# Retrieval stage: eight load buffers instead of four, state sums issued earlier, output product moved behind the numerators' transposes, division moved ahead of the last sum

## What was changed

Every load buffer of the stage has eight slots instead of four; the load of a tile now waits for the tile eight before it, is issued ahead of the store, and the store of a tile comes seven rounds behind its load in the program of the queue. On TensorE the state sums (`add_states`) are issued ahead of the wait for ScalarE's copies of the products; the third fill of states comes before the values; the numerators' transposes (`turn_values`) come before the output product (`project`). On VectorE the states are kept after the first weighing instead of after the second, and the division comes before the finishing sum and the third weighing.

```diff
@@ -1720,6 +1720,7 @@
 
 
 RB = 4
+NL = 8
 PAIR = 2 * TILES
 STATES = [2 * (i % TILES) + 1 for i in range(PAIR)]
 FILLS = [-(-n // RB) for n in STATES]
@@ -1763,11 +1764,11 @@
         of2 = ph.sb("of2", [P, 2])
         of4 = ph.sb("of4", [P, 4])
         of8 = ph.sb("of8", [P, 8])
-        qkT = ph.sb("qkT", [P, 4, 4, P])
-        pk = ph.sb("pk", [P, 4, D])
-        vp = ph.sb("vp", [P, 4, H, VP])
-        gt = ph.sb("gt", [P, 4, W1])
-        xn = ph.sb("xn", [P, 4, D])
+        qkT = ph.sb("qkT", [P, NL, 4, P])
+        pk = ph.sb("pk", [P, NL, D])
+        vp = ph.sb("vp", [P, NL, H, VP])
+        gt = ph.sb("gt", [P, NL, W1])
+        xn = ph.sb("xn", [P, NL, D])
         qx = ph.sb("qx", [P, 2, 2, 2, P])
         asb = ph.sb("asb", [P, 2, 2, 8, P])
         st = ph.sb("st", [P, 2 * 2 * TILES, 2, 8, ONE])
@@ -1790,8 +1791,8 @@
 
         const_in = ph.sem("const_in")
         passed = ph.sem("passed")
-        sig = lambda name, unit=1: ph.event(name, unit, credit=5)
-        loaded = [sig(f"loaded{u}", 16 * 5) for u in range(4)]
+        sig = lambda name, unit=1: ph.event(name, unit, credit=NL)
+        loaded = [sig(f"loaded{u}", 16 * 5) for u in range(NL)]
         stored = [sig(f"stored{u}", 2 * 16) for u in range(2)]
         q_spread = sig("q_spread")
         acc_begun = sig("acc_begun")
...
@@ -1833,25 +1834,29 @@
                 sp.dma_start(dst, src).then_inc(const_in, 16)
             ph.give_credits(sp)
 
+            def load(t, k, i):
+                u = i % NL
+                sp.wait_ge(*s_done(t + 1 - NL))
+                for dst, src in ((qkT[:, u], qk_t[t].rearrange("p (c t) -> p c t", t=P)),
+                                 (pk[:, u], pk_d[t]),
+                                 (vp[:, u], v_d[t].rearrange("p (h d) -> p h d", d=VP)),
+                                 (gt[:, u], gates_d[t]), (xn[:, u], xn_d[t])):
+                    sp.dma_start(dst, src).then_inc(loaded[u].sem, 16)
+
+            def store(t, k, i):
+                sp.wait_ge(*s_done(t + 1))
+                for r in range(2):
+                    sp.dma_start(s1[t].rearrange("p (c r x) -> p r c x", c=2, r=2)[:, r],
+                                 so[:, i % 2].rearrange("p (r c x) -> p r c x", c=2, r=2)[:, r]) \
+                        .then_inc(stored[i % 2].sem, 16)
+
             def body(k, i):
-                if at := behind(k, i, 4):
-                    t, _, j = at
-                    sp.wait_ge(*s_done(t + 1))
-                    for r in range(2):
-                        sp.dma_start(s1[t].rearrange("p (c r x) -> p r c x", c=2, r=2)[:, r],
-                                     so[:, j % 2].rearrange("p (r c x) -> p r c x", c=2, r=2)[:, r]) \
-                            .then_inc(stored[j % 2].sem, 16)
                 if at := behind(k, i, 0):
-                    t, _, j = at
-                    u = j % 4
-                    sp.wait_ge(*s_done(t - 3))
-                    for dst, src in ((qkT[:, u], qk_t[t].rearrange("p (c t) -> p c t", t=P)),
-                                     (pk[:, u], pk_d[t]),
-                                     (vp[:, u], v_d[t].rearrange("p (h d) -> p h d", d=VP)),
-                                     (gt[:, u], gates_d[t]), (xn[:, u], xn_d[t])):
-                        sp.dma_start(dst, src).then_inc(loaded[u].sem, 16)
-
-            rounds_of(sp, body, 4)
+                    load(*at)
+                if at := behind(k, i, NL - 1):
+                    store(*at)
+
+            rounds_of(sp, body, NL - 1)
             for u in range(2):
                 sp.wait_ge(*stored[u](ALL // 2))
 
...
@@ -1986,24 +1991,25 @@
                     products(*new)
                 for f in range(min(fills - 1, 2)):
                     read_states(*old, f)
+                if newer:
+                    add_states(*newer)
                 if new:
                     pe.wait_ge(*a_copied(2 * new[0] + 2))
                 if done:
                     turn_on(*done)
-                if newer:
-                    add_states(*newer)
+                if fills == 4:
+                    read_states(*old, 2)
                 if old:
                     if done:
                         pe.wait_ge(*on_copied(done[0] + 1))
                     values(*old)
+                if old:
+                    turn_values(*old)
                 if done:
                     if newer:
                         pe.wait_ge(*s_kept(8 * newer[0] + 8))
                     project(*done)
-                if fills == 4:
-                    read_states(*old, 2)
                 if old:
-                    turn_values(*old)
                     read_states(*old, fills - 1)
 
             rounds_of(pe, body, 3)
...
@@ -2085,22 +2091,25 @@
                 ve.wait_ge(*projected(t + 1))
                 ve.wait_ge(*stored[i % 2](half(k, i)))
                 ve.wait_ge(*links(k, i, STATES[i]))
-                ve.scalar_tensor_tensor(out=so[:, i % 2], in0=p_w, scalar=gt[:, i % 4, 0:1], in1=acc[:, i % 4],
+                ve.scalar_tensor_tensor(out=so[:, i % 2], in0=p_w, scalar=gt[:, i % NL, 0:1], in1=acc[:, i % 4],
                                         op0=ALU.mult, op1=ALU.add).then_inc(s_done.sem, 1)
 
             def body(k, i):
                 newer, _, old, done = (behind(k, i, lag) for lag in range(4))
                 fills = FILLS[old[2]] if old else 0
-                for f in range(min(fills - 1, 2)):
-                    weigh(*old, f)
+                if fills > 1:
+                    weigh(*old, 0)
                 if newer:
                     keep_states(*newer)
+                if fills > 2:
+                    weigh(*old, 1)
+                if old:
+                    divide(*old)
                 if done:
                     finish(*done)
-                if fills == 4:
+                if fills > 3:
                     weigh(*old, 2)
                 if old:
-                    divide(*old)
                     weigh(*old, fills - 1)
 
             rounds_of(ve, body, 3)
```

More of the change, by code:

```diff
@@ L1816, in retrieve @@
         block = ph.block()
-        quarter = lambda k, i: k * (PAIR // 4) + i // 4
+        eighth = lambda k, i: k * (PAIR // NL) + i // NL
         half = lambda k, i: k * (PAIR // 2) + i // 2
@@ L1863, in spread @@
             def spread(t, k, i):
-                gp.wait_ge(*loaded[i % 4](quarter(k, i) + 1))
+                gp.wait_ge(*loaded[i % NL](eighth(k, i) + 1))
                 gp.wait_ge(*a_made(t - 1))
                 for m in range(2):
-                    ins = gp.tensor_tensor(qx[:, i % 2, :, m], qkT[:, i % 4, 0:2],
+                    ins = gp.tensor_tensor(qx[:, i % 2, :, m], qkT[:, i % NL, 0:2],
                                            of2[:, m:m + 1].unsqueeze(2).broadcast_to((P, 2, P)), ALU.mult)
@@ L1882, in begin @@
                 gp.tensor_tensor(acc[:, i % 4].rearrange("p (r c x) -> p r c x", r=2, c=2),
-                                 xn[:, i % 4].rearrange("p (c r x) -> p r c x", r=2, c=2),
-                                 gt[:, i % 4, 0:1].unsqueeze(2).unsqueeze(3).broadcast_to((P, 2, 2, SEG)),
+                                 xn[:, i % NL].rearrange("p (c r x) -> p r c x", r=2, c=2),
+                                 gt[:, i % NL, 0:1].unsqueeze(2).unsqueeze(3).broadcast_to((P, 2, 2, SEG)),
                                  ALU.mult).then_inc(acc_begun.sem, 1)
@@ L1920, in products @@
                         rows = slice(32 * r, 32 * r + 32)
-                        mm = pe.matmul(p_a[:, r, c], qkT[rows, i % 4, 2 + c], qx[rows, i % 2, c], start=True, stop=True)
+                        mm = pe.matmul(p_a[:, r, c], qkT[rows, i % NL, 2 + c], qx[rows, i % 2, c], start=True, stop=True)
                 mm.then_inc(a_made.sem, 1)
             def add_states(t, k, i):
-                pe.wait_ge(*loaded[i % 4](quarter(k, i) + 1))
+                pe.wait_ge(*loaded[i % NL](eighth(k, i) + 1))
                 pe.wait_ge(*a_copied(2 * t - 1))
@@ L1929, in add_states @@
                         rows = slice(seg * SEG, seg * SEG + SEG)
-                        mm = pe.matmul(p_s[:, seg, c], pk[rows, i % 4, c * P:c * P + P],
-                                       vp[rows, i % 4, 8 * c:8 * c + 8, 0:ONE], start=True, stop=True)
+                        mm = pe.matmul(p_s[:, seg, c], pk[rows, i % NL, c * P:c * P + P],
+                                       vp[rows, i % NL, 8 * c:8 * c + 8, 0:ONE], start=True, stop=True)
                 mm.then_inc(s_made.sem, 1)
@@ L1941, in read_states @@
                         rows = slice(SEG * r, SEG * r + SEG)
-                        mm = pe.matmul(p_r[:, bank_pair(i, f), r, c, 0:(n1 - n0) * SEG], qkT[rows, i % 4, c],
+                        mm = pe.matmul(p_r[:, bank_pair(i, f), r, c, 0:(n1 - n0) * SEG], qkT[rows, i % NL, c],
                                        st[rows, slot(i, n0):slot(i, n1), c, 4 * r:4 * r + 4, 0:DH], start=True, stop=True)
@@ L1949, in values @@
                     for h in range(4):
```

(6 more changed lines are left out.)

## The computation

```python
S_chunk = jnp.einsum('bnchk,bnchv->bnhkv', pkc, vc)
S_cum = jnp.cumsum(S_chunk, axis=1)          # state after each segment
S_excl = S_cum - S_chunk
inter = jnp.einsum('bnchk,bnhkv->bnchv', pqc, S_excl)
A = jnp.einsum('bnchk,bndhk->bnhcd', pqc, pkc) * tri
intra = jnp.einsum('bnhcd,bndhv->bnchv', A, vc)
...
attn_out = ((inter + intra) / denom[..., None]).reshape(B, T, D) @ Wo.T
x_out = x + attn_out
...
h_retrieved = jnp.einsum('btn,bthk,bnhkv->bthv', gates_cached, pq, boundary_states)
return gate_current * x_out + h_retrieved
```

## The kernel as it stood

| | before |
|---|---|
| time, median of three runs (lowest to highest) | 4630.83 us (4621.99 to 4639.01) |
| time of the profiled execution, its span | 4630.6 us, 4629.0 us |
| first and last start of the line that finishes a tile (L2088) | 3174.9 us, 3944.9 us |
| stretch from 3160 to 3945 us: TensorE busy, VectorE busy | 564.43 us, 427.13 us |
| the same stretch: ScalarE busy, GpSimd busy | 182.96 us, 287.76 us |

### Its profile

The page is one execution under the profiler, slowest core; times in us unless marked ns, Lnnn a source line. Parts: engine busy times, 40 slices in busy tenths (PEclk is TensorE's granted clock), DMA queues, the critical chain, the costliest instruction groups (busy, mean ns, idle before and its releaser), DMA issues. The chain is left out here.

```text
span 4629.0 us, 86177 instructions
## 1 busy us (share of the span) xinstructions
PE 3973.9 (86%) x26448; PEld 2795.4 (60%) x26448; DVE 2821.8 (61%) x5176; ACT 1891.8 (41%) x3625; POOL 1389.0 (30%) x1724
## 2 busy tenths in 40 slices
PE   8959999999788888789989989996677767699998
PEld 5534444444255565579978868874555555477776
DVE  7967878778344434245434446664545555588887
ACT  4527777777533323246411124442222222233333
POOL 5522222222113113100000012213333333477776
PEclk9969999999899998889999989997888888899999
DMA  6874445444222222132257734442222222111111
GB/s 220 283 155 86 85 85 93 83 86 81 70 84 80 91 73 90 46 108 102 82 183 237 229 109 144 144 138 84 77 73 74 78 77 68 55 54 54 52 52 52
DMA packets 399180, 476.59 MB, mean 103 GB/s; under 512 B 91793, under 2 KB 302353, under 8 KB 397906
## 3 DMA queue, kind: packets, MB, share of 16 engines
q1 hardware_dynamic: 396754, 464.82, 35.5%
q0 software_dynamic: 2176, 8.39, 0.6%
HBM read 269.60 MB, written 201.88 MB: 102 GB/s over the span
## 5 line engine op out<-in xcount | busy, mean ns | idle before, releaser
L706 ACT ACTIVATE at_pt<-at_st 128x512 f32<-128x512 f32 x1152 | 625.3, 596 | 216.4 <-PE at_st L621 202.2
L743 DVE TENSOR_REDUCE at_parts<-at_sm 128x8 f32<-128x1024 f32 x320 | 390.3, 1220 | 151.4 <-PE at_sm L604 98.2
L573 POOL TENSOR_SCALAR_AFFINE_SELECT at_pt<-at_pt 128x256 f32<-128x256 f32 x512 | 199.5, 408 | 716.8 <-ACT at_pt L706 716.8
L621 PEld LDWEIGHTS at_st<-at_qs,at_ks 64*128 64x128 f32 x1536 | 134.7, 191 | 378.9 <-ACT at_pt L706 336.3
L621 PE MATMUL at_st<-at_qs,at_ks 64*128 64x512 f32 (+3 forms) x1536 | 294.2, 421 | 76.9 <-ACT at_pt L706 52.8
L741 DVE TENSOR_REDUCE at_parts<-at_sm 128x2 f32<-128x1024 f32 x256 | 312.4, 1220 | 32.1 <-PE at_sm L597 28.6
L897 POOL TENSOR_TENSOR di_lg<-di_lg,di_mb 128x1024 f32<-128x1024 f32 x64 | 166.0, 2631 | 544.9 <-ACT di_mb L1000 544.9
L638 PE MATMUL at_o<-at_pt,at_vs 128*32 128x512 f32 (+3 forms) x3072 | 327.1, 514 | 0.7 <-ACT at_nmt L695 0.4
L2071 DVE SCALAR_TENSOR_TENSOR rt_acc<-rt_p_r,rt_gt,rt_acc 128x256 f32<-128x256 f32 x512 | 247.2, 483 | 111.5 <-PE rt_p_r L1942 93.8
L597 PE MATMUL at_sm<-at_ks,at_qs 48*128 48x128 f32 (+3 forms) x2304 | 274.8, 327 | 42.6 <-DMA at_ks<-s_qk_parts 28.0
L2017 ACT ACTIVATE rt_asb<-rt_p_g 128x1024 f32<-128x1024 f32 x128 | 124.0, 1021 | 370.1 <-PE rt_p_g L1921 370.1
(11 more groups left out here) (232 smaller groups left out, 8502.9 us busy)
## 6 DMA issues: line engine op xcount, KB each, us to landing
s_qk_parts<-pr_part_t SPq DMA_DIRECT2D x64, 512.0 KB, 5.0
s_ec_t<-di_ect SPq DMA_DIRECT2D x64, 512.0 KB, 2.6
mx_ect<-s_ec_t SPq DMA_DIRECT2D x64, 512.0 KB, 3.6
at_qs<-s_qk_parts SPq DMA_DIRECT2D x192, 128.0 KB, 4.2
at_ks<-s_qk_parts SPq DMA_DIRECT2D x192, 128.0 KB, 6.6
s_o_t<-at_ot SPq DMA_DIRECT2D x64, 256.0 KB, 2.3
mx_ot<-s_o_t SPq DMA_DIRECT2D x64, 256.0 KB, 3.8
s_v<-pm_vp SPq DMA_DIRECT2D x64, 256.0 KB, 2.3
```

The source lines that it names most:

```text
L621: mm = pe.matmul(st[(2 * n + par) % 3][:, at:at + w], ks[u][half(par, 64), r, j * P:j * P + P], qs[u][half(par, 64), r, q0:q0 + w], start= ...
L706: ac.activation(pt[n % NP][:, par], st[(2 * n + par) % 3][:, :], ACT.Exp, scale=DH ** -0.5) \
L743: ve.tensor_reduce(to[:, :, at:at + 3 * step_of + 1:step_of], sm[m % 2][:, :, :].rearrange("p a (x n) -> p a x n", n=P), AX.X, ALU.max).th ...
```

## On the chip

The edit saved 3.6% of the run time.

The changed kernel takes 4464.18 us (median of four runs, 4453.61 to 4465.53) against 4626.41 us (four runs) for the kernel before. The ratio is 0.9641, with a 95% interval from 0.9614 to 0.9669: 162 us faster by the medians.

The account below looks back on a forecast made before the run. The prediction took TensorE, through its waits, to bound the retrieval stage: 180 us removed less 45 and 30 gave 105 us, with some 5 us for the clock 110 us; likeliest 4520 us, range 4470 to 4575 us.

Parts of the forecast that it names:

- the wait for the load: TensorE in the retrieval stage: eight buffers start loads some five rounds ahead, so its 95.5 us of idle time go.
- most of the wait for the kept states: TensorE ahead of the output product: put behind the transposes, it finds the states kept; most of 50.4 us goes.
- most of the one for the division: TensorE ahead of the products: the division runs under output product and last fill; most of 34.2 us goes.
- a copy by ScalarE that the output product had hidden: TensorE between values and their transposes: waits for ScalarE's 0.60 us copy, about 0.7 us with signal, 45 us over 64 tiles.
- tiles bound by VectorE: Tiles reading 13 or 15 states: VectorE needs about 11.5 us a round against 9 to 10 for small tiles; costs 30 us.
- The 180 us: TensorE's idle time in the retrieval stage: removed waits for loads, kept states and division, together 180 us.
- The 47.5 us for ScalarE's copies of the products: TensorE's wait ahead of the transposes for ScalarE's copies: 47.5 us stay, perhaps a little shorter.
- the clock may rise above 0.86, worth a little: TensorE's granted clock in the retrieval stage: may rise above 0.86 with shorter waits, some 5 us gained.
- The other side: VectorE waits for transposes with weighing left; its 93.8 us fill waits grow by TensorE's saving; about 4660 us, slower 0.03.

## Review

### Why the prediction was partly right

**The main cause.** The kernel before ran at the pace of a loop through its own loads. A load could start only when the tile four before it was finished, it landed 7.85 us later, and state sums, kept states and output product led in 5.19 us to the next finishing sum: 13.04 us in a round read from the trace, 12.2 us on average. TensorE waited for the load in 47 of the 63 rounds after the first. Eight buffers cut that loop; with them and the old order the kernel took 4579 us instead of 4631. They gave no more because VectorE's order was nearly as slow: eight sums of 0.48 us stood ahead of the states that the output product waits for. With the buffers and the states kept after the first weighing the kernel took 4503 us. With the earlier state sums, the third fill ahead of the values and the division ahead of the third weighing as well it took 4455 us, about as much as the whole change (4464 us). The new order without the buffers took 4823 us: the order alone loses about 190 us, and behind the buffers it gains about 115 us. The parts don't add up; the buffers decide what the order is worth. Of the stage's 163.1 us, 95.7 are idle time of TensorE and 67.4 are shorter matmuls at a higher clock.

**The waits: right in sum, in part by luck.** The forecast took away the wait for the load, most of the wait for the kept states and most of the one for the division, 180 us, and added 45 us for a copy by ScalarE that the output product had hidden and 30 us for tiles bound by VectorE, 105 us net. TensorE's idle time in the stage fell by 95.7 us (217.7 to 122.0). The uncovered copy cost 49.0 us where 45 were said, counting GpSimd's 8.7 us in it, and TensorE's wait for VectorE's weighing grew by 16.0 us where 30 were said. Other terms were off and cancelled. The 180 us counted three waits whole, though the forecast called two of them gone only for the most part, and 15.9 of the 95.5 us for loads were the first tile's wait, which eight buffers can't remove. The 47.5 us for ScalarE's copies of the products were to stay and fell to 24.9 us. And 22.2 us ahead of the values, for ScalarE's copy of the turned quotients, were not foreseen; the earlier state sums alone, with eight buffers, brought 30.3 us there.

**The step that failed: the clock.** The forecast said that with the waits shorter "the clock may rise above 0.86, worth a little", and set 5 us for it. It was worth 67 us: the same matmuls kept TensorE busy for 552.4 us before and 484.9 us after, at a granted clock of 0.87 and 0.95. That is more than the whole miss: with 67 us in this term the forecast would have been 172 us, 10 above the 162 measured, where it said 110. The trace of before had it in sight: in a round with a wait of 2.90 us for a load, the output product took 2.08 us at a granted clock of 0.50, where another took 1.13 us at 1.00; these are the two levels, 1.2 and 2.4 GHz. That idle time was the reason was shown by filling it: with three matmuls a round that nothing reads, put ahead of the wait, the kernel before ran at 0.95 in this stage and 15 us faster by the medians, though it had more to do. And the new order without the buffers, idle for 315.0 us, ran at 0.75 with 633.9 us of busy TensorE.

The Trainium skill, "TensorE: Matmul & The Clock Gate", section "HAM oscillation — how this bites in real kernels", describes short bursts of matmuls between waits for DMA, after each of which the next tile starts at half the clock. This trace agrees in part: in 16 of the 47 rounds with such a wait the state sums right behind the wait took 1.26 to 1.28 us, the half level, but in 25 of them 0.73 us, and in the round of the 2.90 us wait the clock fell only after them, ahead of the output product.

**The loop: not seen.** The 95.5 us that end with a load were read as one wait among four, each to be taken off by itself. Taken off alone it brought 52 us, because the wait for the kept states grew from 50.4 to 103.5 us; the sum came out near the truth only because the change removed both. The forecast gave no reason why the two could be added.

**The other side.** The way to a slower kernel was that VectorE would stand before the division waiting for the transposes, with weighing still to do. It does stand there, 76.4 us ahead of the division's first step against 22.3 before, but its waits for fills fell at the same time from 93.8 to 69.5 us. With the output product ahead of the transposes again and the division behind the finishing sum the kernel took 4455 us, which the runs hardly tell from 4464: these two steps bring nothing that was measured, and whether they cost a little stays open.

### What to carry to other kernels

Follow a wait for a load back to what let the load start: if that is the end of a tile a few rounds ago, the wait is a loop, and a reordering that moves the tile's end later in the round can cost time until the buffers are deeper: here about 190 us. Run parts of a change alone, since one part can lose by itself and win behind the other. And where TensorE waits at a granted clock below one, add to the gain of a removed wait what its matmuls would take at the other level: here 67 us beside 96 us.

### What was not expected of the hardware

Adding work to a waiting TensorE made the kernel slightly faster: 192 matmuls that nothing reads, 105.7 us of busy time, and 4616 us instead of 4631 (ratio 0.9953, 0.9928 to 0.9977). The matmuls behind the wait were shorter by 17 and 18% (343 to 285 ns, 501 to 411 ns).
